# The sigmoid gate of a graph layer finished on ScalarE where it is made, instead of on GpSimd where it is used

## What was changed

ScalarE makes a second pass over each tangent tile, in place: it waits for the tangent and works out 0.5 t + 0.5. TensorE's banks are freed by the tangent (`tanh_done`), and the store waits for the second pass (`gate_done`). `half_gate` on GpSimd is gone, so that the blend waits for the load of the gate itself.

```diff
-def half_gate(pool, le, b):
-    pool.wait_ge(le.gate_in.sem, le.gate_in.done(b, 16))
-    pool.sem_inc(le.alone_pool, 1)
-    pool.tensor_scalar(le.gate[:, :, :], le.gate[:, :, :], 0.5, 0.5, ALU.mult, ALU.add
-                       ).then_inc(le.gate_done.sem, 1)
...
 def blend(pool, le, b, t):
 
     if t == 0:
-        pool.wait_ge(le.gate_done.sem, le.gate_done.done(b, 1))
+        pool.wait_ge(le.gate_in.sem, le.gate_in.done(b, 16))
...
-        gate_done = steps("gate_done", NT)
+        tanh_done, gate_done = steps("tanh_done", NT), steps("gate_done", NT)
...
-            + [(("z", t), (gate_done, t + 1)) for t in range(NT)]
+            + [(("z", t), (tanh_done, t + 1)) for t in range(NT)]
...
-                if at in (6, 12):
-                    half_gate(pool, le, FIRST if at == 6 else SECOND)
...
                     act.activation(gate[:, t], gate_bank(f, t)[:, 0:D], ACT.Tanh, scale=0.5
-                                   ).then_inc(gate_done.sem, 1)
+                                   ).then_inc(tanh_done.sem, 1)
+                    act.wait_ge(tanh_done.sem, tanh_done.done(f, t + 1))
+                    act.activation(gate[:, t], gate[:, t], ACT.Copy, bias=0.5, scale=0.5).then_inc(gate_done.sem, 1)
...
                         if (att.index, pr) == (0, 1):
-                            pe.wait_ge(gate_done.sem, gate_done.done(att, 2))
+                            pe.wait_ge(tanh_done.sem, tanh_done.done(att, 2))
...
                     gather(pool, le, pre, 3)
-                    half_gate(pool, le, pre)
```

More of the change, by code:

```diff
@@ L192, in __init__ @@
         self.adj_in = Steps(sem("adj_in"), 16)
-        self.gate_done = steps("gate_done", 1)
         self.share_done = steps("share_done", NT)
@@ L760, in _ @@
         def _(pool):
-            for s in (rstd_done, le.rstd_done, le.mask_done, le.gate_done, le.feat_done, le.x1_done):
+            for s in (rstd_done, le.rstd_done, le.mask_done, le.feat_done, le.x1_done):
                 pool.sem_inc(s.sem, s.credit)
@@ L811, in load_consts @@
                               ).then_inc(le.consts_in, 16)
-            for s in (adj_cast, h0_done, hi_done, adjT_done, cshi_done, th_done, hs_done, gate_done,
+            for s in (adj_cast, h0_done, hi_done, adjT_done, cshi_done, th_done, hs_done, tanh_done, gate_done,
                       hm_done, thT_done, qbrow_done, grow_done, qb_done, oT_done, raw_done):
```

## What the kernel has to compute

```python
def _L0_gnn_ref(feat_in, adj, W, b, w_src, w_dst, H_w, H_b):
    ...
    feat_out = jax.nn.elu(feat_out)
    gate = jax.nn.sigmoid(feat_in @ H_w.T + H_b)
    return gate * feat_out + (1.0 - gate) * feat_in
...
h = jnp.maximum(_layernorm(x, axis=-1), 0.0)
x = x + _L0_gnn_ref(h, adj, ...)
h = jnp.maximum(_layernorm(x, axis=-1), 0.0)
x = x + _L1_gnn_ref(h, ..., adj)
```

## Where the time went without the edit

| what | before |
| --- | --- |
| time, median of 3 | 1872.9 us (1871.91 to 1873.98) |
| profiled execution: time, span | 1874.03 us, 1871.7 us |
| PE busy | 1798.7 us (96%) |
| DVE busy | 1541.3 us (82%) |
| ACT busy | 1102.7 us (59%) |
| POOL busy | 535.0 us (29%) |
| chain that ended last | PE 86%, DVE 5%, issue 4%, ACT 4%, POOL 0% |
| graph stage (60 to 780 us), PE, DVE, ACT, POOL busy | 709.62, 647.96, 365.49, 85.51 us |
| dense stage (780 to 1860 us), PE, DVE, ACT, POOL busy | 1040.99, 857.19, 708.15, 445.94 us |

### One profiled run, no edit

How to read it: one execution, slowest core, us unless ns; L and a number is a source line. 1 busy time by engine, 2 the same in 40 slices (tenths; PEclk the granted TensorE clock), 3 DMA queues, 4 the chain that set the end, 5 groups by cost and what they waited for, 6 DMA issues and landing times.

```text
span 1871.7 us, 30071 instructions
## 1 busy us (share of the span) xinstructions
PE 1798.7 (96%) x9360; PEld 1175.2 (63%) x9360; DVE 1541.3 (82%) x2973; ACT 1102.7 (59%) x2488; POOL 535.0 (29%) x478
## 2 busy tenths in 40 slices
PE   5999999999999999978899999999999999999999
PEld 4555555555555555536667776777677777777776
DVE  4888899998998998867688878887888888788766
ACT  4455555454554444527676766766676667676654
POOL 0000011111111011005435543654365345535110
PEclk9999999999999999989999999999999999999999
DMA  4333533344453333333442343344234523452221
GB/s 125 137 142 127 183 129 140 142 142 159 142 214 125 126 139 121 128 107 117 118 138 79 121 152 109 100 124 157 87 105 135 163 66 126 135 158 62 63 74 57
DMA packets 112321, 232.80 MB, mean 124 GB/s; under 512 B 13138, under 2 KB 75108, under 8 KB 112164
## 3 DMA queue, kind: packets, MB, share of 16 engines
q1 hardware_dynamic: 93444, 205.31, 31.8%
q10 hardware_dynamic: 18720, 25.58, 5.5%
HBM read 154.32 MB, written 63.95 MB: 117 GB/s over the span
## 4 chain that ended last, share of the span: by engine, by line
PE 86%; DVE 5%; issue 4%; ACT 4%; DMA 1%; POOL 0%; SPq 0%; DVEq 0%; ACTq 0%; POOLq 0%
PE g_ps_o L1119 18%; PE a_ps_f L1669 17%; PE a_ps_o L1736 10%; PE a_ps_p L1723 9%; PE g_ps_f L1000 9%; PE a_ps_m L1669 6%; PE a_ps_s L1712 5%; PE a_ps_s L1713 5%; DVE g_prob L1254 3%; PE g_ps_t L1090 3%; PE g_ps_f L1069 2%; PE a_ps_f L1676 1%; PE g_ps_f L1008 1%; ACT g_thT L877 1%; ACT g_h L844 1%
## 5 line engine op out<-in xcount | busy, mean ns | idle before, releaser
L1254 DVE SCALAR_TENSOR_TENSOR g_prob<-g_g_all,g_qb,g_adjT 128x512 f32<-128x512 f32 x768 | 539.8, 773 | 59.1 <-PE g_ps_o L1119 57.3
L1119 PE MATMUL g_ps_o<-g_prob,g_h 128*33 128x512 f32 x1536 | 378.1, 601 | 8.7 <-DVE g_prob L1254 8.7
L1825 DVE CUSTOM_DVE_ANT_0 a_prob<-a_ps_s,a_mask 128x512 f32<-128x512 f32 x384 | 250.2, 688 | 155.3 <-PE a_ps_s L1713 153.5
L1606 ACT ACTIVATE a_prob<-a_prob,a_neg_max 128x512 f32<-128x512 f32 x384 | 274.2, 715 | 154.5 <-DVE a_neg_max L1825 152.4
L1119 PEld LDWEIGHTS g_ps_o<-g_prob,g_h 128*33 128x33 f32 x1536 | 87.9, 111 | 239.6 <-issue 154.6
L1736 PE MATMUL a_ps_o<-a_probT,a_v 128*64 128x512 f32 x768 | 206.9, 617 | 0.0
L1723 PE MATMUL a_ps_p<-a_ident,a_prob 128*128 128x128 f32 x1536 | 202.1, 273 | 0.0
L1723 PEld LDWEIGHTS a_ps_p<-a_ident,a_prob 128*128 128x128 f32 x1536 | 179.4, 141 | 30.5 <-ACT a_probT L1612 2.9
L777 POOL TENSOR_TENSOR g_rstd<-g_mv,a_minus_half 128x4 f32<-128x4 f32 x16 | 19.3, 1204 | 622.2 <-DVE g_mv L1174 613.1
L398 ACT ACTIVATE a_half<-a_ps_f,a_b_cols 64x512 fp32r<-64x512 f32 x192 | 131.0, 682 | 91.4 <-PE a_ps_f L1669 86.6
L1712 PE MATMUL a_ps_s<-a_half,a_half 128*128 128x512 f32 x384 | 155.1, 404 | 8.5 <-DMA a_half<-a_half 6.4
(11 more groups left out here) (177 smaller groups left out, 3646.7 us busy)
## 6 DMA issues: line engine op xcount, KB each, us to landing
g_g_all<-g_rows_scratch SPq DMA_DIRECT2D x96, 512.0 KB, 5.8
raw_scratch<-g_raw SPq DMA_DIRECT2D x16, 794.0 KB, 3.4
a_raw<-raw_scratch SPq DMA_DIRECT2D x16, 794.0 KB, 6.1
g_xin<-x SPq DMA_DIRECT2D x16, 768.0 KB, 6.3
h_scratch<-g_h SPq DMA_DIRECT2D x16, 768.0 KB, 3.2
gate_scratch<-g_gate SPq DMA_DIRECT2D x16, 768.0 KB, 5.7
a_gate<-gate_scratch SPq DMA_DIRECT2D x16, 768.0 KB, 8.0
a_h<-h_scratch SPq DMA_DIRECT2D x16, 768.0 KB, 9.7
```

The source lines that it names most:

```text
L1119: pe.matmul(ps_o[pr % 2][64 * a:64 * a + GE + 1, :], h2[att.parity][:, m, h], prob[:, n % 8], start=m == 0, stop=m == NT - 1).then_inc(pro ...
L1254: dve.scalar_tensor_tensor(out=prob[:, n % 8], in0=g_all[:, g_slot(b, pr) + a], scalar=qb[p][:, m, h:h + 1], in1=adjT[p][:, m], op0=ALU.ma ...
L1606: act.activation(tile, tile, ACT.Exp, bias=neg_max[:, h, t:t + 1], scale=-1.0, accum_out=den[:, h, t:t + 1]).then_inc(exp_done.sem, 1)
L1825: dve.tensor_tensor_reduce(out=prob[:, prob_slot(b, g, t, a)], in0=ps_s[a][:, :], in1=mask[b.parity][:, t], scale=-1.0 / AE ** 0.5, scalar ...
```

## A guess before measuring

It took TensorE to bound the dense slot, with GpSimd off the path and ScalarE's added pass hidden in idle time. The sum was 1872.9 + 0 to 1 - 0 = about 1873; it predicted 1873.2 us, from 1870.5 to 1876.0.

## On the chip

About level: a run takes 0.48% less time than it did.

| what | before | after |
| --- | --- | --- |
| time, median of 5 | 1873.6 us (1871.91 to 1876.15) | 1864.47 us (1861.5 to 1865.92) |
| ratio | 1 | 0.9952, 95% interval 0.9941 to 0.9963 |
| profiled execution: time, span | 1874.03 us, 1871.7 us | 1861.5 us, 1859.7 us |

The account below looks back on a forecast made before the run.

Parts of the forecast that it names:

- the second pass on ScalarE costs nothing in a steady slot: Graph stage, ScalarE: the added pass, about 0.49 us, fits in 1.24 us of idle time; cost on the path 0.
- The first slot, priced at up to 1 us: Graph stage, first slot: two gate tiles are ready together, so the two passes may cost up to 1 us once.
- GpSimd's 1.48 us are worth nothing because GpSimd waits for VectorE two blends later: Dense stage: GpSimd's later 5.25 us wait for VectorE swallows the 1.48 us removed per batch; gain on the path 0.
- the chain of waits through a dense slot is TensorE but for 1.4% of "issue", with no GpSimd in it: Whole dense slot: TensorE makes up all but 1.4% of the chain, GpSimd none, supporting a path gain of 0.
- a gain would need a stall at the turn between the stages to fall out differently: Turn from one stage to the other: a gain was expected only from a changed stall there; faster had chance 0.05.

## Looking back

### Why the prediction was wrong

The prediction was no change, about 1873 us. The kernel took 1864.47 us instead of 1873.6, ratio 0.9952 (0.9941 to 0.9963). The main cause: in each dense slot VectorE's second elu ran while GpSimd added the bias and made the mask, and was held until they ended, and the scaling of the gate in front of bias and mask had put both 1.48 us later in the slot. Without it, VectorE gets free about 1.5 us sooner and TensorE saves 0.71 us per slot in twelve slots and some 1.06 us in the one before them, 9.55 us in all.

- **That the second pass on ScalarE costs nothing in a steady slot** held. It takes 0.53 us (0.49 was assumed) out of 1.24 us of idle time, and the tangents are 1.73 us apart against 1.74 us before. The first slot, priced at up to 1 us, cost nothing either: TensorE's lead (how much earlier its work comes than in the kernel before) was 1.23 us ahead of that slot's gate tiles and 1.25 us behind them. With the second passes in and a pass on GpSimd kept the kernel took 1874.69 us, a ratio of 1.0009 (1.0 to 1.0019).
- **That GpSimd's 1.48 us are worth nothing because GpSimd waits for VectorE two blends later** is the step that failed. The wait is real and stays (5.25 us before, 5.20 us after), but it only asks who waits for GpSimd's results. GpSimd also held VectorE up while it worked: the two elu operations took 2.18 and 2.13 us beside the bias and the mask, and 0.56 us each in the same slot with GpSimd idle, and ended 0.41 and 0.40 us behind the end of the bias and of the mask. With the scaling only moved behind the mask, all of GpSimd's work kept and nothing added on ScalarE, the kernel took 1863.59 us. With the elu alone moved out of the way of bias and mask, and GpSimd's order left as it was, it took 1863.69 us. Both leave the cause in the meeting, not in the amount of work.
- **That the chain of waits through a dense slot is TensorE but for 1.4% of "issue", with no GpSimd in it** was read rightly and taken for too much. 1.4% of the 68 us read is 0.95 us, more than the 0.71 us that were gained per slot: 0.41 us of it stood ahead of the transposes for the next batch, labelled "issue", where the bank that they need was freed by VectorE 0.11 us before they began; the rest, ahead of other products, stayed. The held operations of 2.18 and 2.13 us counted as busy time of VectorE, so neither this chain nor the table of TensorE's waits names GpSimd.
- **That a gain would need a stall at the turn between the stages to fall out differently** missed too. The turn from the graph stage to the dense stage gave no gain and took 1.27 us of the lead; the gain came slot by slot, about 1.06 us in the first and 0.71 us in each of the twelve that follow, and once 0.97 us in the graph slot where GpSimd had scaled the first batch's gate beside VectorE's products (eight of them 7.82 us before, 6.60 us after).

The Trainium skill states the rule behind this ("SBUF — State Buffer", section "Who interferes with whom"): an instruction of VectorE with two inputs in SBUF contends with one of GpSimd that reads SBUF, for a shared read interface, as an exclusive lock held for the whole instruction. The traces agree: the elu reads two SBUF tensors and took up to 2.18 us instead of 0.56, and the row maximum, which reads one tensor from PSUM and one from SBUF, took 0.69 us beside the bias (at 1179.28 in the changed kernel) and 0.68 us with GpSimd idle (at 1195.08 in the kernel before). By this rule the dense slot has to be read for which VectorE operations with two SBUF inputs lie beside GpSimd's, and in the trace before they are the pair of 2.18 and 2.13 us.

Not settled: the last slot gave a further 1.6 us in the profile of the changed kernel. There GpSimd's bias waits for a load. Before, it began at 1804.01, 0.18 us ahead of a VectorE operation, which then took 3.85 us; in the changed kernel it began at 1794.58, 0.80 us behind the start of the same operation, which took 0.75 us. With the second passes in and a pass on GpSimd kept, this slot was 1.57 us shorter than before too, so the shorter slot does not need GpSimd's scaling to be gone. What set when the load landed was not tried, and neither was what took 1.27 us at the turn between the stages; there the three other kernels that were run lost between 0.08 and 1.22 us, so it is not the change alone that moves it.

### What to carry to other kernels

An operation removed from an engine with idle time is not free of effect: it moves what follows it on that engine, and with GpSimd it moves the stretches in which VectorE's operations with two SBUF inputs are held. Before pricing such a change, compare the longest and the median duration of one VectorE line (here 2.18 against 0.56 us) and lay the long ones beside GpSimd's timeline. Where a busy engine's chain has an "issue" of some tenths of a microsecond in every slot, look for who freed the bank or buffer just before it; moving one step of the other engine (here the elu, by one step) can be worth as much as taking work away.

### What the runs showed of the hardware

In the kernel before, GpSimd's bias, 3.5 us, held a VectorE operation that had begun 1.74 us behind it until it ended, and VectorE's operation then took 0.41 us more. The mask began 0.09 us behind the bias, and VectorE's next operation, begun at 1188.45, was held by it in turn, so that two operations of 0.56 us took 4.35 us from 1186.23 to 1190.58. GpSimd loses less: its mask took 2.09 us beside the elu and 1.90 us with the elu out of the way. The scaling of the gate took 1.92 us beside VectorE's products and 1.48 us in the dense slot.
